# Second attention pass without mask products: negated keys, a clamp on ScalarE, zeros written by GpSimd

## What was changed

Keys are negated where they leave the projection, so both passes compute negated scores; the first pass takes a minimum where it took a maximum, and its mask has the value +1e30. GpSimd lowers the minimum slightly (the guard) before it is turned. The second pass has no mask product: its score products start their group themselves, ScalarE clamps the diagonal blocks from below at zero with a Relu in PSUM before the exponential (whose scale is negative), and after the exponential GpSimd writes zeros above the diagonal of the probabilities with an affine select, for which the product with V waits. The score products of 256 columns over one 128-wide tile become 128 wide. Five pieces go ahead of the product with V in their slot, the wait for a free bank of the second pass stands at its own product in five of the eight slots, and on GpSimd four scatters and one rsqrt move to other slots.

```diff
 MASKED = -1e30
+GUARD = 2.0 ** -9
 RSQRT_MAGIC = float(0x5F3759DF)
...
+        PIECE_AHEAD = ((0, 5), (1, 1), (2, 1), (2, 3), (3, 5))
+        CUT = (0, 1, 2, 3)
...
 
-        SCATTER_NEXT = ((0, 5), (0, 6), (1, 3), (1, 4))
+        SCATTER_NEXT = ((0, 1), (0, 3), (0, 5), (1, 0))
...
 
                 wait(pe, red_done, 8 * s + u - 1 if there(s, 0, 31) else 8 * 32)
-                if second:
-                    t = s - 2
-                    wait(pe, exp_done, tiles2(t, u - 2, 1) if u >= 2 else tiles2(t - 1, u + 6, 1))
+                if second and (u in (M_SLOT, PAIRED, PAIRED + 1) or u // 2 not in CUT):
+                    free_second(s - 2, u)
+            def free_second(t, u):
+                wait(pe, exp_done, tiles2(t, u - 2, 1) if u >= 2 else tiles2(t - 1, u + 6, 1))
...
                     wait(pe, ld_stack[g], 64 * (b + 1) if g else 64 * b)
-                width = max(2 * P, P * (i + 1))
+                width = P * (i + 1)
...
-                q0 = min(P * j, T - 2 * P)
+                if u not in (M_SLOT, PAIRED, PAIRED + 1) and j in CUT:
+                    free_second(t, u)
+                q0 = P * j
                 if u >= PAIRED:
                     for hh in range(2):
-                        last = mm(in_pairs(banks2(u)[0])[:, hh, :], kst[0:ROWS, g, 2 * pr + hh, bass.ts(j, P)], qst[0:ROWS, g, 2 * pr + hh, q0:T],
-                                  start=False, stop=True, skip_group_check=True)
+                        last = mm(in_pairs(banks2(u)[0])[:, hh, 0:T - q0], kst[0:ROWS, g, 2 * pr + hh, bass.ts(j, P)], qst[0:ROWS, g, 2 * pr + hh, q0:T],
+                                  start=(j in CUT), stop=True, skip_group_check=True)
                     last.then_inc(p2_done, 1)
                     return
                 for hh in range(2):
                     h = 2 * pr + hh
                     mm(ps[:, banks2(u)[hh], 0:T - q0], kst[0:ROWS, g, h, bass.ts(j, P)], qst[0:ROWS, g, h, q0:T],
-                       start=False, stop=True, skip_group_check=True).then_inc(p2_done, 1)
+                       start=(j in CUT), stop=True, skip_group_check=True).then_inc(p2_done, 1)
 
             def pv(t, bt, g, j):
                 wait(pe, exp_done, tiles2(t, 2 * j + 1, 1))
+                if j in CUT:
+                    wait(pe, cut_done, len(CUT) * t + CUT.index(j) + 1)
                 if j == 0:
                     wait(pe, pv_out, t)
...
             def turn_max(s, g):
 
-                wait(pe, red_done, 8 * s)
+                wait(pe, guard_done, s)
                 nc.tensor.transpose(ps[0:TT * GH, M_BANK, M_COLS], mx[:, (g - 1) % 2].rearrange("p h i -> p (h i)"), ident)\
                     .then_inc(maxT_done, 1)
...
-                        if second and u < PAIRED:
+                        if second and u < PAIRED and u // 2 not in CUT:
                             mask2(u)
...
                         if second:
                             pass2(s - 2, (g - 2) % 4, u)
+                        if (g, u) in PIECE_AHEAD:
+                            piece(b, g, u)
                         if u in (3, 5, 7) and (not isinstance(b, int) or 0 <= s - 2 <= 31):
                             pv(s - 2, b - (g < 2), (g - 2) % 4, (u - 3) // 2)
                         if u == 1 and (not isinstance(b, int) or 0 <= s - 3 <= 31):
                             pv(s - 3, b - (g < 3), (g - 3) % 4, 3)
-                        if (g, u) in pieces(b):
+                        if (g, u) in pieces(b) and (g, u) not in PIECE_AHEAD:
                             piece(b, g, u)
...
             def exps(t, u):
                 j, pr = u // 2, u % 2
-                q0 = min(P * j, T - 2 * P)
+                q0 = P * j
+                if j in CUT:
+                    wait(act, p2_done, tiles2(t, u, 1 if u < PAIRED else 0))
+                    own = ps[:, banks2(u)[0]:banks2(u)[0] + 2, 0:P] if u < PAIRED else in_pairs(banks2(u)[0])[:, :, 0:P]
+                    A(own, own, ACT.Relu).then_inc(floor_done, 1)
+                    act.wait_ge(floor_done, 2 * len(CUT) * t + 2 * CUT.index(j) + pr + 1)
                 if u >= PAIRED:
                     wait(act, p2_done, tiles2(t, u, 0))
                     if pr == 0:
                         wait(act, pv_done, 4 * t + j - 1)
                     A(probs[:, j % 2, 2 * pr:2 * pr + 2, P * j:T],
                       in_pairs(banks2(u)[0])[:, :, P * j - q0:T - q0], ACT.Exp,
-                      scale=float(DH) ** -0.5).then_inc(exp_done, 1)
+                      scale=-float(DH) ** -0.5).then_inc(exp_done, 1)
                     return
                 for hh in range(2):
                     wait(act, p2_done, tiles2(t, u, hh))
                     if pr == 0 and hh == 0:
                         wait(act, pv_done, 4 * t + j - 1)
                     A(probs[:, j % 2, 2 * pr + hh, P * j:T], ps[:, banks2(u)[hh], P * j - q0:T - q0], ACT.Exp,
-                      scale=float(DH) ** -0.5).then_inc(exp_done, 1)
+                      scale=-float(DH) ** -0.5).then_inc(exp_done, 1)
...
-                A(negmax[:, (g - 1) % 2, :], ps[0:TT * GH, M_BANK, M_COLS], ACT.Copy, scale=-1.0).then_inc(negmax_out, 1)
+                A(negmax[:, (g - 1) % 2, :], ps[0:TT * GH, M_BANK, M_COLS], ACT.Copy, scale=GUARD / 2 - 1.0).then_inc(negmax_out, 1)
...
-                    A(qk_b[:, n % 2, :], bank_of(b, g, u - 1), ACT.Identity, bias=bqk[:, part:part + 1])\
+                    A(qk_b[:, n % 2, :], bank_of(b, g, u - 1), ACT.Identity, bias=bqk[:, part:part + 1],
+                      scale=-1.0 if n % 2 else 1.0)\
...
+            A(bqk[:, 2:4], bqk[:, 2:4], ACT.Copy, scale=-1.0).then_inc(bk_turned, 1)
+            act.wait_ge(bk_turned, 1)
...
                     both = ps[:, banks1(u)[0]:banks1(u)[0] + 2, :] if u >= PAIRED else in_pairs(banks1(u)[0])
-                    V.reduce_max(mx[:, g % 2, 2 * pr:2 * pr + 2, i], both[:, :, 0:P * (i + 1)], AXX)\
+                    V.tensor_reduce(mx[:, g % 2, 2 * pr:2 * pr + 2, i], both[:, :, 0:P * (i + 1)], AXX, ALU.min)\
...
-            def rsqrt(before, mv, rs, done, newton_step):
-
...
+            def cut(t, j):
+                if not 0 <= t <= 31 or j not in CUT:
+                    return
+                wait(pool, exp_done, tiles2(t, 2 * j + 1, 1))
+                block_ = probs[:, j % 2, :, bass.ts(j, P)]
+                G.affine_select(block_, block_, [[0, GH], [1, P]], ALU.is_ge, zero, base=0, channel_multiplier=-1)\
+                    .then_inc(cut_done, 1)
+            def guard(s, g):
+                low = mx[:, (g - 1) % 2]
+                wait(pool, red_done, 8 * s)
+                wait(pool, guard_done, s - 1)
+                G.tensor_scalar(mx_far[:], low, 0.0, GUARD, ALU.min, ALU.mult).then_inc(guard_half, 1)
+                pool.wait_ge(guard_half, s)
+                G.tensor_tensor(low, low, mx_far[:], ALU.add).then_inc(guard_done, 1)
...
             def body_slot(b, g, u):
                 s = 4 * b + g
+                if u % 2 == 0 and b >= 0:
+                    cut(*((s - 2, u // 2 - 1) if u else (s - 3, TT - 1)))
+                if u == 0 and 1 <= s <= 32:
+                    guard(s, g)
...
                 if (g, u) == (3, 1) and there(b, 0, 5):
                     wait(pool, mv1_done, b + 3)
                     wait(pool, xn_done, b + 2)
-                    rsqrt(b + 1, mv1, rs1, rs1_done, newton1)
+                    rsqrt(b + 1, mv1, rs1, rs1_done, newton1, (0,))
+                if (g, u) == (3, 2) and there(b, 0, 5):
+                    rsqrt(b + 1, mv1, rs1, rs1_done, newton1, (1, 2))
...
```

More of the change, by code:

```diff
@@ L176, in attention_phase @@
         mx = sb("mx", [P, 2, GH, TT])
+        mx_far = sb("mx_far", [P, GH, TT])
         negmax = sb("negmax", [TT * GH, 2, P], F32R)
@@ L236, in attention_phase @@
         hilo_half = sem("hilo_half")
+        bk_turned, guard_half, guard_done = sem("bk_turned"), sem("guard_half"), sem("guard_done")
+        floor_done, cut_done = sem("floor_done"), sem("cut_done")
         st_first, ld_first = ([sem(f"{name}{i}") for i in range(2)] for name in ("st_first", "ld_first"))
@@ L471, in mask2 @@
             def mask2(u):
-                j = u // 2
-                at = P * j - min(P * j, T - 2 * P)
+                at = 0
                 if u >= PAIRED:
@@ L614, in body @@
                             mask1(u)
-                        if second and u >= PAIRED:
+                        if second and u >= PAIRED and u // 2 not in CUT:
                             mask2(u)
@@ L1026, in _, with rsqrt @@
             G = nc.gpsimd
-            def rsqrt(before, mv, rs, done, newton_step):
-                k = [0]
+            def rsqrt(before, mv, rs, done, newton_step, parts=(0, 1, 2)):
+                k = [(0, 6, 10)[parts[0]]]
                 def step(ins):
@@ L1037, in rsqrt @@
                 v, y, a = rs[:, 0, :], rs[:, 1, :], rs[:, 2, :]
-                step(G.tensor_scalar(v, mv[:, :, 1], EPS, None, ALU.add))
```

(20 more changed lines are left out.)

## What the kernel has to compute

```python
x = x + attn(layernorm(x))    # q, k, v = x W + b, rotary on q and k
                              # scores = q k^T / sqrt(16); -inf where key > query
                              # softmax(scores) v, then Wo and bo
x = x + ffn(layernorm(x))     # top 2 of 8 experts, capacity 153 per batch element and expert
                              # (silu((t w_fc + b) * (t w_gate + b))) w_proj + b, weighted sum of the two
```

## Baseline

| what | value |
|---|---|
| median of 3 runs | 1222.16 us (1217.38 to 1222.33) |
| profiled execution | time 1221.72 us, span 1219.9 us |
| TensorE (PE) busy | 1180.7 us, 97% |
| VectorE (DVE) busy | 730.8 us, 60% |
| GpSimd (POOL) busy | 675.0 us, 55% |
| ScalarE (ACT) busy | 480.8 us, 39% |

### Profiler output for the unedited kernel

The page is one execution under the profiler, slowest core; times in us unless marked ns, Lnnn a source line. Parts: engine busy times, 40 slices in busy tenths (PEclk is TensorE's granted clock), DMA queues, the critical chain, the costliest instruction groups (busy, mean ns, idle before and its releaser), DMA issues. The chain is left out here.

```text
span 1219.9 us, 22765 instructions
## 1 busy us (share of the span) xinstructions
PE 1180.7 (97%) x8356; PEld 1009.4 (83%) x8356; DVE 730.8 (60%) x1560; ACT 480.8 (39%) x988; POOL 675.0 (55%) x948
## 2 busy tenths in 40 slices
PE   5899999999999999989999999999999999999997
PEld 4566767676777666678999999999999999999987
DVE  7887888888888877765433333343333333335866
ACT  2255555555555555543322333333333223332321
POOL 3434244444454540777665556666666655567773
PEclk9999999999999999998999999999999999999999
DMA  5986755555655454333122122121211221224645
GB/s 134 269 284 172 220 139 157 138 156 139 170 138 154 135 163 126 119 125 110 61 71 68 63 83 101 44 88 61 71 61 62 70 66 65 76 73 145 199 126 165
DMA packets 83678, 148.36 MB, mean 122 GB/s; under 512 B 9951, under 2 KB 61044, under 8 KB 79598
## 3 DMA queue, kind: packets, MB, share of 16 engines
q1 hardware_dynamic: 65664, 111.38, 31.3%
q0 software_dynamic: 7936, 26.34, 6.7%
q10 hardware_dynamic: 9968, 9.19, 2.4%
HBM read 93.57 MB, written 53.61 MB: 121 GB/s over the span
## 5 line engine op out<-in xcount | busy, mean ns | idle before, releaser
L1808 POOL TENSOR_TENSOR al<-hid,ah 128x384 fp32r<-128x384 f32 (+1 forms) x168 | 179.7, 1069 | 207.8 <-DVE ah L1655 207.8
L1619 ACT ACTIVATE fc<-ps,b_fc 128x384 f32<-128x384 f32 (+1 forms) x192 | 115.7, 602 | 443.4 <-PE ps L80 437.3
L1762 DVE SCALAR_TENSOR_TENSOR gated<-ps,b_gate,fc 128x384 f32<-128x384 f32 (+1 forms) x192 | 123.3, 642 | 212.5 <-PE ps L80 210.8
L919 DVE TENSOR_REDUCE mx<-ps 128x2 f32<-128x256 f32 (+3 forms) x256 | 206.1, 820 | 36.5 <-PE ps L490 35.0
L490 PE MATMUL ps<-kst,qst 65*128 65x256 f32 (+2 forms) x512 | 145.4, 365 | 2.9 <-DMA kst<-qk_parts 2.9
L672 ACT ACTIVATE probs<-ps 128x512 f32<-128x512 f32 (+1 forms) x256 | 122.3, 545 | 49.8 <-PE ps L508 48.4
L1749 DVE TENSOR_TENSOR o_sb<-ps,b_proj 128x256 f32<-128x256 f32 x80 | 33.9, 424 | 156.0 <-PE ps L80 145.5
L664 ACT ACTIVATE probs<-ps 128x256 f32<-128x256 f32 (+1 forms) x128 | 62.7, 491 | 125.2 <-PE ps L502 124.2
L1582 ACT ACTIVATE hid<-gated 128x384 f32<-128x384 f32 (+1 forms) x192 | 102.7, 535 | 15.6 <-POOL al L1808 9.1
L1068 POOL TENSOR_TENSOR rope_c<-qk_b,rope_table 128x512 f32<-128x512 f32 x32 | 43.1, 1348 | 109.5 <-ACT qk_b L701 90.4
L80 PE MATMUL ps<-xh,wg_hi 128*128 128x384 f32 (+1 forms) x384 | 103.6, 351 | 0.0
(11 more groups left out here) (214 smaller groups left out, 2498.3 us busy)
## 6 DMA issues: line engine op xcount, KB each, us to landing
qst<-qk_parts SPq DMA_DIRECT2D x62, 256.0 KB, 5.0
kst<-qk_parts SPq DMA_DIRECT2D x62, 256.0 KB, 5.5
qk_parts<-hilo SPq DMA_DIRECT2D x30, 512.0 KB, 4.3
slot_tokens<-zeros POOLq DMA_DIRECT2D x12, 816.0 KB, 6.4
rows<-slot_tokens SPq DMA_DIRECT2D x24, 384.0 KB, 4.3
slot_outputs<-o_sb SPq DMA_DIRECT2D x72, 128.0 KB, 1.7
raw<-in_wf SPq DMA_DIRECT2D x8, 1024.0 KB, 5.4
raw<-in_wg SPq DMA_DIRECT2D x8, 1024.0 KB, 7.3
```

The source lines that it names most:

```text
L919: V.reduce_max(mx[:, g % 2, 2 * pr:2 * pr + 2, i], both[:, :, 0:P * (i + 1)], AXX)\
L1619: A(fc[:, hc % 2, 0:width], ps[:, FC + hc % 2, 0:width], ACT.Identity, bias=b_fc[:, e, hc:hc + 1]).then_inc(fc_out, 1)
L1762: V.scalar_tensor_tensor(gated[:, hc % 2, 0:width], ps[:, GATE + hc % 2, 0:width], b_gate[:, e, hc:hc + 1], fc[:, hc % 2, 0:width], ALU.ad ...
L1808: G.tensor_tensor(al[:, at, 0:width], hid[:, hc % 2, 0:width], ah[:, at, 0:width].bitcast(F32), ALU.subtract).then_inc(al_done, 1)
```

## Forecast, written ahead of the run

TensorE was taken as the bound at 14.8 us a step; without masks it and VectorE would allow 12.4. About half of the 2.4 us realised, 1.1 us over 32 steps, is 35 us: 1187 us, range 1160 to 1222.

## Measured

The edit cost 3.2% of the run time.

| | time | ratio to the kernel before |
|---|---|---|
| before | 1221.22 us, median of 4 | |
| after | 1258.41 us, median of 4 (1255.84 to 1266.91) | 1.0323, interval 1.0294 to 1.0351 |

The change costs 37 us. In the profiled executions (span 1254.1 against 1219.9 us) the last exponential of the attention phase ends at 542.9 us and not at 506.4 us, 36.5 us later; what follows takes 711.2 us against 713.6. The eviction of the turned minima comes once a step and marks the steps. By these marks the 36.5 us lie in three places: the first eight steps take 121.5 us against 110.9, the next 23 take 344.1 against 331.6, and from the last mark to the last exponential it is 27.1 us against 13.9.

What follows compares the result with a forecast made beforehand.

Steps and rivals of the forecast that it cites:

- TensorE sets the pace: Steady stretch of the attention phase: TensorE bounds the kernel, busy 309.41 of 310.00 us, VectorE 259.66.
- The masks are worth 2.2 us a step: Second pass on TensorE: removing the mask products saves their busy time, 23.6 + 22.6 us in 21 steps.
- 2.4 as the bound: Steady step: most that TensorE could save, from 14.8 to 12.4 us, where VectorE also needs 12.4 us.
- About half of the gain is realised, 1.1 us a step: Attention steps: about half of 2.4 us comes through, as pieces put in front hide part of the waits; 35 us over 32 steps.
- The prediction's way to a slower kernel: Products with V wait for GpSimd at four places a step, 0.75 us each: 19 us net, 1241 us; slower given 0.12.
- GpSimd's load was summed: GpSimd, steady step: 6.7 us of present work plus 2.5 to 5.1 us for four passes over 512 elements.
- the 75% or more that the prediction gave for all engines: Steady step after the change: all four engines 75 to 100% busy and in order.
- The two small operations of the guard: GpSimd, ahead of the turn of the minima: added to its load each step, with no size given.
- ScalarE's Relu: ScalarE, second pass: eight a step at 384 ns, 7.8 + 3.1 = 10.9 us, plus a wait between each Relu and its exponential.
- The narrow products: TensorE, second pass: score products narrowed from 256 to 128 columns, eight a step, counted as 0.2 us a step.

## Review

### Why the prediction was wrong

The main cause of the slowdown: TensorE's product with V now waits for zeros that GpSimd writes in its program order, behind other work of GpSimd. Between 60 and 545 us TensorE stood idle for 30.8 us in front of these products, in the kernel before for none. Without the zeros the changed kernel took 1225.8 us against 1258.4; with the zeros alone added, the kernel before rose from 1222.4 to 1266.0 us. With GpSimd's split of queries and keys into a high and a low part shortened to a quarter of its columns the changed kernel took 1237.1 us, and the kernel before did not change (1221.5 us). The account of the change, each part by what its removal gave on top of the ones before it:

| part | us |
|---|---|
| mask products out, narrow products, pieces and waits moved (1221.2 to 1206.4 us) | -14.8 |
| guard on GpSimd ahead of the turn (1206.4 to 1213.4 us) | +7.0 |
| clamp on ScalarE (1213.4 to 1225.8 us) | +12.4 |
| zeros on GpSimd (1225.8 to 1258.4 us) | +32.6 |
| sum | +37.2 |

The parts depend on the order. With the clamp left out, the zeros cost 51.2 us (1213.4 to 1264.6 us), and with the zeros in place leaving out the clamp gave nothing back.

**TensorE sets the pace, because it is busy 99.8% of the steady stretch: misread.** Busy time of matmuls is a union of durations, and most of a short matmul's duration overlaps the next one's. The Trainium skill, "Perfetto Trace Analysis", section "Identifying the Most-Contended Engine", says that matmul busy share is no good measure of how close a kernel is to TensorE's limit, since matmuls are pipelined, and names two others, one of them the busy share of weight loads. The trace agrees: weight loads were busy 219.55 of 310.00 us (71%), and with masks, guard, clamp and zeros all left out the kernel took 15 us less, while TensorE's matmuls still show 304.35 of 310.

**The masks are worth 2.2 us a step: the term that was mis-sized.** It was taken from the busy time of two groups, 23.6 + 22.6 us in 21 steps. The columns say otherwise: a mask of 128 columns lasts 222 ns and one of 256 lasts 272, 50 ns for 128 columns, so a slot's 256 columns take about 0.1 us and the eight slots of a step 0.8 us. A slot of the same shape shows it. In the kernel before, from the first mask product on:

```profile
263.60 0.28 PE L479 MATMUL ps<-later_bf,ident_bf 128*128 128x128 bf16 x2
...
263.71 0.27 PE L465 MATMUL ps<-causal_bf,ident_bf 128*128 128x256 bf16 x1
...
263.74 0.48 PE L490 MATMUL ps<-kst,qst 65*128 65x256 f32 x2
...
264.06 0.52 PE L508 MATMUL ps<-qst,kst 66*128 66x384 f32 x2
```

and in the kernel after:

```profile
278.29 0.27 PE L475 MATMUL ps<-causal_bf,ident_bf 128*128 128x256 bf16 x1
...
278.32 0.48 PE L499 MATMUL ps<-kst,qst 65*128 65x256 f32 x2
...
278.64 0.51 PE L519 MATMUL ps<-qst,kst 66*128 66x384 f32 x2
```

From start to end it is 0.98 us before (263.60 to 264.58) and 0.86 us after (278.29 to 279.15): 0.12 us saved, where 2.2 us a step would be 0.28 a slot. With masks, guard, clamp and zeros all out, a step took 14.4 us against 14.8 (mean of the 20 steps from the fifth mark on, a mark being the once-a-step eviction of the turned minima), a gain of 0.4 us where the prediction had 2.4 as the bound. VectorE probably keeps a part of even the 0.8 us, though no run shows how much: in that kernel TensorE's weight loads ahead of first-pass masks wait 19.7 us of 310 for its reductions (weight load, what it waits for; us, times, longest).

```profile
PEld ps L475 <- DVE mx L935: 10.5, 26, 0.6
...
PEld ps L479 <- DVE mx L935: 9.2, 15, 1.3
```

**About half of the gain is realised, 1.1 us a step: wrong, and the step that turned the sign.** It took the waits for ScalarE and GpSimd as hidden in part by the pieces put in front of the product with V. They were not hidden: over the same 20 steps a step went from 14.8 to 15.5 us. The prediction's way to a slower kernel, waits for GpSimd at the four products with V of a step, was the right mechanism at 12%, and sized at 19 us net, 1241 us. It was too small because it counted the waits against a saving of 2.4 us a step that is not there, and because it was sized for a steady step alone. The last exponential came 36.5 us later, and of these 10.6 us fall in the first eight steps and 13.3 after the last mark.

**GpSimd's load was summed, its order was not read.** The sum (6.7 + 2.5 to 5.1 us of 14.8) was right: 206.06 us of 310 in 20 steps is 10.3 us a step. As a share of the expected step of 13.7 us it is 67 to 86%, not the 75% or more that the prediction gave for all engines; measured were 66%. But GpSimd executes in order, and it also carries passes of 1.3 to 2.2 us, of which some wait for other engines. The two small operations of the guard were named and given no price; they cost 7.0 us. The Trainium skill, "PSUM — Partial Sum Buffer", section "Engine vs sequencer instructions", calls the queues of ScalarE, VectorE and GpSimd strictly first in, first out. The trace agrees: 43 of the 128 products with V began within 0.3 us of their select's end, and in 38 of them the select had begun 0.9 us or more behind the exponential, for instance the one at 309.62 us, 0.9 us late for the 1.60 us of the split in front of it. The worst place is the end, where a weight pass of the experts stands in the same order. From the last mark to the last exponential it took 13.9 us before, 27.1 after, 16.6 without the zeros, and still 27.2 with the split shortened. In the kernel after:

```profile
516.76 0.87 ACT L692 ACTIVATE probs<-ps 128x384 f32<-128x384 f32 x2
...
518.60 1.00 POOL L1151 DMA_INDIRECT slot_tokens<-hn,put_at  x1 [0.18 <-issue]
519.91 0.97 POOL L1151 DMA_INDIRECT slot_tokens<-hn,put_at  x1 [0.31 <-issue]
...
520.88 4.55 POOL L1250 TENSOR_TENSOR wg_lo<-raw,wg_hi 128x2048 fp32r<-128x2048 f32 x1
...
525.63 0.63 POOL L1083 TENSOR_SCALAR_AFFINE_SELECT probs<-probs 128x512 f32<-128x512 f32 x1 [0.20 <-POOLq L1253]
...
526.41 1.48 PE L532 MATMUL ps<-probs,v_sb 128*17 128x384 f32 x8 [2.68 <-POOL probs L1083]
```

The last exponential that this select needs ended at 517.63 us. The select began 8.0 us later, behind the select before it, two scatters and the pass of 4.55 us, which ends at 525.43, and TensorE stood idle for 2.68 us. In the kernel before the same pass, 6.53 us long there, held up no product with V.

**ScalarE's Relu: right in size (373 ns against 384), and not what decided.** Without it, but with the zeros, the kernel took 1264.6 us; without zeros it costs 12.4 us, for which the prediction had no term.

**The narrow products were said to save little, 0.2 us a step.** No run separates them. Between 256 and 128 columns a pair of second-pass products in the timeline goes from 0.40 to 0.34 us; four such pairs a step would be 0.24 us (estimate), close to what was said.

### What to carry to other kernels

Size a removed matmul by what its columns add to the spacing of its neighbours, not by the busy time of its group; for short matmuls the latter was over twice too much here. Before a dependence is put on an engine that nobody waited for, read that engine's program order at each place, at the first and last steps too: its spare time is of no use when a long pass stands ahead of the short one. A test for it is cheap: shorten that other work, once with and once without the dependence. And when two parts of a change wait in one chain, take each out alone and both together, as their prices need not add up.

### What the runs showed of the hardware that was not expected

The affine select over 128 x 512 floats took 636 ns (median) and up to 1.14 us. All 12 that took over 0.9 us ran beside a VectorE operation with both of its inputs in SBUF: 1.09 us at 309.62 us, for instance, while a VectorE addition that takes 0.68 us at other places took 1.44. A quarter of the elements took 293 ns; if the rest goes by the number of elements, some 0.18 us are fixed (estimate from these two sizes).

TensorE's granted clock fell after stretches with idle time. Between 60 and 545 us it was 0.96 in the kernel after and 1.00 in the kernel before. Its two levels are 1.0 and 0.5 of full speed (2.4 and 1.2 GHz), so about 40 us of these 485 were at the lower level, which cost at most 20 us (estimate). These are stretches of 10 us near the end of the attention phase of the kernel after (TensorE's busy time is the first number after the length; the granted clock is the last but two):

```profile
500.00:510.00 10.00, 8.65 (x65) 5.65 (x64) 9.08 (x22) 6.62 (x17) 5.33 (x19) 1.00 0.16 53
510.00:520.00 10.00, 5.27 (x37) 2.42 (x33) 5.51 (x7) 6.70 (x16) 8.63 (x7) 0.77 0.22 67
520.00:530.00 10.00, 5.81 (x41) 3.18 (x37) 5.66 (x17) 3.60 (x9) 9.32 (x7) 0.67 0.63 211
530.00:540.00 10.00, 9.25 (x44) 4.26 (x48) 0.68 (x2) 6.11 (x17) 5.71 (x6) 0.54 0.09 30
540.00:550.00 10.00, 7.56 (x69) 5.70 (x62) 5.95 (x15) 5.94 (x13) 6.63 (x6) 1.00 0.40 116
```

Before the product with V at 518.52 us TensorE stood idle for 3.29 us. Its select had begun 4.1 us behind its exponential, for two scatters on GpSimd, of which the first took 5.48 us beside VectorE's weight passes, where others take 1.0. In the three stretches from 510 us on the clock was at its lower level for part of the time, from 530 to 540 us for nearly all of it (0.54); eight product instructions with V of 512 columns took 1.91 us there and 1.05 us at full clock. So waits at the end cost twice, once as idle time and once as slower products after them. How much of the 13.3 us lost there, or of the 37 in all, is the clock's was not measured apart.
